# TensorE's sixteen groups written out instead of looped, each with both of its variants

## The edit

TensorE no longer calls `groups`; its body is emitted sixteen times with plain numbers for g, the parity and the turn. Each of the sixteen copies still holds the flag load, the test and both variants of the group. The small test inside `lora_a` stays too. ScalarE and VectorE keep their loop through `groups`, and SyncE its own.

```diff
--- before.py
+++ after.py
@@ -817,7 +817,8 @@
                 down(g, FB - 2, first, pair, [1])
                 down(g, FB - 1, first, pair)
 
-            groups(pe, body)
+            for g in range(NG):
+                body(g, g % 2, g // 2, g == 0, g == NG - 1)
             for at in range(6):
                 post(NG - 1, at)
```

## What the kernel has to compute

```python
# first layer: x = x + ffn0(x @ L0_cond_weight[itok_B_3_7].T)
gate = x @ W_gate.T + 0.5 * (x @ A_gate[idx].T) @ B_gate[idx].T
up   = x @ W_up.T   + 0.5 * (x @ A_up[idx].T) @ B_up[idx].T
act  = silu(gate) * up
down = act @ W_down.T + 0.5 * (act @ A_down[idx].T) @ B_down[idx].T
# then a softmax-gated mixture of 4 small LoRAs of rank 8, beside a dense product with W
x    = x + down @ W.T + b + mixture(down)
```

## Baseline

| | before |
|---|---|
| device time, median of 3 runs | 1275.01 us (1269.92 to 1275.01) |
| span of the profiled execution | 1276.1 us |
| TensorE matmul busy | 1158.5 us (91%), 8252 instructions |
| VectorE busy | 626.8 us (49%) |
| ScalarE busy | 495.0 us (39%) |
| GpSimd busy | 29.0 us (2%) |
| DMA | 109.17 MB, mean 86 GB/s |
| chain that ended last | TensorE 85%, issue 6%, DMA 3%, SyncE's queue 3%, VectorE 2% |

### Profiler output for the unedited kernel

The page is one execution under the profiler, slowest core; times in us unless marked ns, Lnnn a source line. Parts: engine busy times, 40 slices in busy tenths (PEclk is TensorE's granted clock), DMA queues, the critical chain, the costliest instruction groups (busy, mean ns, idle before and its releaser), DMA issues.

```text
span 1276.1 us, 26322 instructions
## 1 busy us (share of the span) xinstructions
PE 1158.5 (91%) x8252; PEld 1098.6 (86%) x8253; DVE 626.8 (49%) x1678; ACT 495.0 (39%) x1381; POOL 29.0 (2%) x21
## 2 busy tenths in 40 slices
PE   5999789599999799979997999799979997999997
PEld 4787568499999799979997989799979997999996
DVE  5564544556555445545444545444544454445453
ACT  3233112345444344434343434343434343434442
POOL 1000610000000000000000000000000000000000
PEclk9999899889999999989998989999989999999998
DMA  7330686542231313231313131313131313131310
GB/s 253 128 129 29 193 252 194 165 113 80 60 94 42 90 29 92 53 87 33 96 46 87 33 94 42 87 30 97 45 86 30 90 47 88 31 95 46 90 29 18
DMA packets 100183, 109.17 MB, mean 86 GB/s; under 512 B 18320, under 2 KB 71312, under 8 KB 99130
## 3 DMA queue, kind: packets, MB, share of 16 engines
q1 hardware_dynamic: 91946, 88.60, 25.2%
q10 hardware_dynamic: 6928, 12.76, 2.7%
q0 software_dynamic: 1152, 5.64, 1.5%
HBM read 86.04 MB, written 20.88 MB: 84 GB/s over the span
## 4 chain that ended last, share of the span: by engine, by line
PE 85%; issue 6%; DMA 3%; SPq 3%; DVE 2%; ACT 0%; ACTq 0%
PE bank L763 22%; PE bank L567 18%; PE bank L569 17%; PE bank L568 17%; PE bank L736 3%; PE bank L791 2%; DMA xs<-in_x 2%; PE bank L710 1%; PE bank L711 1%; PE bank L688 1%; DMA wd<-in_w_down 1%; SPq L493 1%; SPq L378 1%; PE bank L780 1%; DVE xl L1065 1%
## 5 line engine op out<-in xcount | busy, mean ns | idle before, releaser
L567 PE MATMUL bank<-xt_hi,wg_hi 128*128 128x256 f32 (+1 forms) x704 | 209.1, 297 | 60.6 <-issue 60.6
L1414 DVE TENSOR_TENSOR sg<-sg,bank 128x256 f32<-128x256 f32 (+1 forms) x176 | 73.9, 420 | 358.7 <-ACT sg L1022 358.6
L1022 ACT ACTIVATE sg<-bank 128x256 f32<-128x256 f32 (+1 forms) x176 | 67.5, 383 | 455.0 <-PE bank L736 454.9
L569 PE MATMUL bank<-xt_hi,wg_lo 128*128 128x256 f32 (+1 forms) x704 | 204.8, 291 | 0.0
L568 PE MATMUL bank<-xt_lo,wg_hi 128*128 128x256 f32 (+1 forms) x704 | 204.6, 291 | 0.0
L567 PE MATMUL bank<-xt_hi,wu_hi 128*128 128x256 f32 (+1 forms) x704 | 201.6, 286 | 0.0
L569 PE MATMUL bank<-xt_hi,wu_lo 128*128 128x256 f32 (+1 forms) x704 | 201.0, 286 | 0.0
L568 PE MATMUL bank<-xt_lo,wu_hi 128*128 128x256 f32 (+1 forms) x704 | 200.9, 285 | 0.0
L567 PEld LDWEIGHTS bank<-xt_hi,wg_hi 128*128 128x128 f32 (+1 forms) x704 | 138.0, 196 | 64.7 <-issue 64.0
L763 PE MATMUL bank<-w_hi,act_hi 128*128 128x274 f32 (+1 forms) x704 | 161.0, 310 | 0.0
L763 PE MATMUL bank<-w_lo,act_hi 128*128 128x274 f32 (+1 forms) x704 | 152.1, 297 | 0.0
(11 more groups left out here) (209 smaller groups left out, 1883.4 us busy)
## 6 DMA issues: line engine op xcount, KB each, us to landing
bst<-in_b_gu SPq DMA_DIRECT2D x128, 96.0 KB, 3.0
ad<-in_a_down SPq DMA_DIRECT2D x128, 88.0 KB, 2.2
bst<-in_b_gu SPq DMA_DIRECT2D x128, 76.0 KB, 2.7
xs<-in_x SPq DMA_DIRECT2D x136, 64.0 KB, 2.3
x_sorted<-x1o ACTq DMA_DIRECT2D x34, 256.0 KB, 2.5
agu<-in_a_gu SPq DMA_DIRECT2D x128, 64.0 KB, 1.9
xo<-x_sorted SPq DMA_DIRECT2D x128, 64.0 KB, 1.8
out<-xo SPq DMA_DIRECT2D x124, 64.0 KB, 1.6
```

Source lines behind the costliest of these rows:

```text
L567: pe.matmul(dst, lhs[0], rhs[0], start=start, stop=False)
L569: return pe.matmul(dst, lhs[1], rhs[0], start=False, stop=stop)
L1022: act.activation(sg[f % 2][0:FW[f], :], gu_bank[f % 2][0:FW[f], 0:GT], ACT.Silu).then_inc(silu_done, 1)
L1414: dve.tensor_tensor(s, s, gu_bank[f % 2][0:FW[f], GT:2 * GT], ALU.mult).then_inc(mul_done, 1)
```

## Forecast, written ahead of the run

TensorE was taken to bound the kernel; removing its six back edges at 5.2 us each saves 31 us, so 1275 less 31 is 1244 us. The forecast was 1245 us, with a range of 1236 to 1256 us.

## Measured

The kernel now needs 3.1% less time.

| | before | after |
|---|---|---|
| device time, median | 1274.38 us | 1233.8 us (1228.51 to 1236.98) |
| ratio after to before, 95% interval | | 0.9694 (0.966 to 0.9728) |
| span of the profiled execution | 1276.1 us | 1230.4 us |
| TensorE matmul busy | 1158.5 us (91%) | 1148.3 us (93%) |
| TensorE idle ahead of a group's first gate matmul | 60.6 us, longest 7.3 | 28.1 us, longest 2.5 |

A forecast was written before the change was run, and what follows sets the result against it.

The forecast's parts named there:

- TensorE sets the end, and idles without waiting for an engine: Over 16 groups: TensorE busy 91% of the span, losing 60.6 us in 15 between-group idle times without waiting for engine or data.
- the freed time: At changes of group: VectorE and ScalarE finish the next group's needs within the small gap, so should not fill time freed.
- the long gap is two jumps in a row, each with a refetch: Where the loop goes back, six gaps of 6.46 to 7.33 us: two jumps, each refetching instructions; the change leaves one.
- The sum: six times 5.2 us, 31 us, for 1245 us: Groups behind the back edge last 67.1 us, the next 61.9 us; six such differences leave 1244 us, predicted as 1245 us.
- The gap term: At the six back edges: the part of the 5.2 us saving taken as idle time, 4.6 us each, 27.6 us.
- short gap "should stay": At all 15 changes of group: the jump over the unused variant stays, so the small gap, 2.2 us on average, remains.
- The clock term: In groups behind the six back edges: the part of the 5.2 us saving taken as clock, 0.6 us each, 3.6 us.
- constants in place of register sums bring nothing: At TensorE's waits: using constants instead of register sums gains nothing that a profile row shows.
- groups 0 and 15, outside the loop, run at the same pace: At the first and last groups, already outside the loop: their equal pace was the ground that straight code itself costs nothing.
- The other side: At jumps over unused variants: four times the code could grow nine gaps by 4.6 us, for 1316 us; slower given 0.04.

## Afterwards

### Why the prediction was right in its mechanism and missed its range

**The main cause.** Written out, TensorE no longer jumps back over the code of four group variants right after it has jumped over an unused variant. Each of the six branches back lasted 4.95 us on average, all of it with TensorE idle, and they are gone. With seven one-pass loops, which take no branch back, the kernel took 1242.5 us against 1275.3 us: 32.7 us (25.5 to 38.4 us) of the 40.6 us gained. The gaps at the six places of the jump back fell there from 6.85 to 2.17 us. Between the ends of groups 0 and 15 its trace is 34.2 us shorter: 28.1 us at these six places, 3.1 us at the nine other changes of group, less 2.4 us for two new gaps. The 5.4 us that are left lie in the matmuls, with which TensorE was busy for 1152.7 us instead of 1158.5 us. In that run the sums in registers were gone too; the runs just below part them from the jumps.

**That TensorE sets the end, and idles without waiting for an engine.** This held. Neither of the other engines filled the freed time: VectorE and ScalarE did the same work (626.8 and 626.5 us, 495.0 and 495.0 us), and with no far jump left at all the 15 gaps went away entirely and the kernel took 1186.4 us.

**That the long gap is two jumps in a row, each with a refetch.** This held, and it was shown by taking the series apart. Moving some 5 us of matmuls between the two jumps, with loop, sums, both variants and packets of instructions as before, cut the gap at the back edge from 6.85 to 1.95 us. Two forward jumps in straight code, with no register sums and kept from being joined, gave 6.9 us at every group and a kernel of 1330.8 us, so direction, loop and sums don't matter. The branches stand in the traces as instructions of TensorE's queue. A far branch here is one that jumps over an unused variant or back to the head of the loop:

| mean us of a far branch | alone, or the first of two | right behind another |
|---|---|---|
| kernel before | 3.77 (forward) | 4.95 (back) |
| written out | 3.77 (forward) | |
| two forward jumps a group | 3.73 | 5.01 |
| work between the two jumps | 3.41 (forward), 3.66 (back) | |
| loop, running variant alone | 3.75 (back) | |
| the same, nothing issued ahead | 3.49 (back) | |
| prefetch hint for the jump back | 3.77 (forward) | 3.48 (back) |

That the branch waits for instructions shows in the packets of the instruction queue. With nothing issued ahead, one packet starts about 1.0 us after a lone branch has begun, takes 1.1 us, and the branch ends 1.4 us after it. Each of the six jumps back in the kernel before, and each of the 16 second jumps forward, has two packets in it that take 1.7 to 1.8 us each on average. Of the 16 jumps forward in the kernel before, 14 have one packet; the two with two packets are the longest, 4.7 and 5.0 us. With the prefetch hint the jump back has one, and took 1.5 us less. In all there are 109 packets in the kernel before and 98 after, and 1.79 MB in 109 packets is 16.4 KB each.

What I had not seen is that the two prices don't add up from the gaps that each shows alone. The jump over the variant alone shows as 1.8 us, the back edge alone as 1.4 us, in series 6.85 us, 3.6 us above their sum. Two things make up the difference. TensorE begins its far jump some 2.5 us before its last issued matmul has ended, so each lone jump hides that much and two in a row hide it only once; with the work issued ahead taken away, a lone back edge showed 3.8 instead of 1.4 us, 2.4 us more. And the second branch lasts 1.2 us longer than a lone one (4.95 against 3.75 us).

**The sum: six times 5.2 us, 31 us, for 1245 us.** As the price of the jumps back it was close, 31 us against 32.7 us in the run with one-pass loops. As the whole change it was 10 us short: the kernel took 1233.8 us. That is 2.2 us under the lower end of the range, 1236 us, which lies inside the spread of the four runs (1228.5 to 1237.0 us); the size of the gain, 34.7 to 43.3 us by its interval, is clear of 31 us. Each 5.2 us was taken as 4.6 us of gap and 0.6 us of clock, and both terms were mis-sized.

- The gap term was 27.6 us (six times 4.6 us; the rows give 4.7 us), on the ground that the short gap "should stay". It was 32.5 us in the two traces: the nine short gaps fell from 2.17 to 1.71 us (4.1 us in all), and the six came down to 1.89 us, not to 2.2 us; a stray gap of 1.36 us takes some of that back. By the branches it comes out so: a second jump with the step up to it cost 5.1 us, not 4.6 us, 31 us for six; the sums gave some 3.5 us, as said below; and the stray gap takes 1.4 us back.
- The clock term was 3.6 us (six times 0.6 us), as if only the groups behind the back edge had a clock to win back. Behind the long gap, at the granted clock of 0.50 of the earlier trace rows, matmuls start every 0.21 us; at the start of group 9 in the kernel after, at 1.00, they start every 0.12 us. What the clock gave was 9.4 us: the slow starts of the 15 groups cost 22.5 us before and 13.1 us after. Seven groups now start at or near full speed, where two did, all of them after a gap of 1.35 to 1.84 us; in the kernel before, seven of the nine groups behind a short gap started slow. The length of the gap alone doesn't decide it, as after the change others with 1.46 to 1.91 us start slow.

**That constants in place of register sums bring nothing.** This step failed, by a small amount. TensorE ran 618 register instructions before and 345 after. From the end of the far branch to the next matmul it took 0.80 us on average before, behind a back edge and at the nine others alike, and 0.57 us after: 0.24 us at each of the 15 changes and some 3.5 us in all. The ground given was that groups 0 and 15, outside the loop, run at the same pace; that doesn't show this price, because it falls at the jumps, where the last issued matmul ends 2.6 us after the first far branch has begun and that branch lasts 3.3 us or more. The run with one-pass loops says nothing of it: it had kept only 352 of these instructions, so the 8.7 us by which it was slower than the straight form are not the sums.

**The other side.** The fear was that with four times the code each jump over a variant would cost as much as a back edge, for 1316 us. The straight code did the opposite, with gaps of 1.35 to 2.54 us. That long gaps at every group do give such a time was shown in another way, by the second jump (1330.8 us).

**What stays open:** why a far branch right behind another, and now and then a lone one, has two packets of instructions in it, why some groups start slow behind a gap as short as that of others, and what makes up the 8.7 us between one-pass loops and straight code.

### What to carry to other kernels

Read each idle time with no releaser on the engine that sets the end, sort the places by what control flow they hold, and take the difference of whole periods (67.1 against 61.9 us here), since the clock behind a gap costs as well (9.4 of 42.2 us here); then allow that the short gaps will move too (from 2.17 to 1.71 us here). Count the far jumps that stand with no work between them: here a second one cost the full 5.1 us, while one with some 5 us of matmuls or more ahead of it showed as 1.4 to 2.0 us. If a loop must stay, put shared work between the end of a large test and the back edge (1240.6 us here, almost what writing the loop out gave); and if a variant can be left out of the program, because no input will need it, that is worth more than the loop (47 us after it was written out, 74 us before). Look at the branches in the trace themselves, and count what ran: a loop of one pass had lost its register sums.

### What the runs showed of the hardware that I had not expected

- The price of a far jump on TensorE didn't depend on its direction: the branch lasts 3.4 to 3.8 us on average alone and 4.95 to 5.0 us right behind another, forward or backward.
- A shorter loop body didn't spare the fetch: with the running variant alone, the back edge still cost 1.4 us and 13 packets more than straight code (82 against 69) over six back edges.
- VectorE and ScalarE take their own back edges at the same places almost for nothing. In the kernel before, ahead of group 3, VectorE's last instruction of group 2 and the first of group 3 (lines 1451 and 1065; start us, us) follow one another, and its branch at line 331 lasts 0.05 to 0.06 us, ScalarE's 0.03 to 0.05 us (ns: shortest, median, longest):

```profile
440.34 0.40 DVE L1451 TENSOR_TENSOR xo<-xo,bank 128x242 f32<-128x242 f32 x1
440.77 0.42 DVE L1065 TENSOR_TENSOR b_mix<-bst,b_hi 32x256 fp32r<-32x256 f32 x1
L331 DVEq COMPARE_BRANCH  x7: 50/56/63, 439.2 to 1203.7; - x7
L331 ACTq COMPARE_BRANCH  x7: 34/50/50, 438.6 to 1203.1; - x7
```

So nothing is hidden behind other work there: the branch itself is short. A pass of VectorE's loop runs 237 instructions and one of ScalarE's 264, against some 1950 of TensorE's; that this is the reason was not tried.
